# A second DMA queue, issued by ScalarE, and one way of second statistics

### What does this kernel compute?

```python
# x: (4, 4096, 1024) f32; w_lin: (16*31, 1024); weight: (1024, 1024)
def attn(x, w_lin):                       # H=16 heads, K=31 taps, R=64
    w = softmax(einsum('btc,fc->btf', x, w_lin).reshape(B, T, H, K), -1)
    # each row t sums the rows t-30..t of its head, weighted by w[t, h, :]
    we = band(w)                          # (B, H, T, T), 31 diagonals
    return einsum('bhts,bhsr->bhtr', we, heads(x))
def ffn(x, weight, alpha, bias):
    delta = 0.7 * mean(abs(weight))
    wt = where(weight > delta, 1, where(weight < -delta, -1, 0))
    return einsum('bsd,od->bso', x, wt * alpha) + bias
x = x + attn(layernorm(x), w_lin)
x = x + ffn(layernorm(x), weight, alpha, bias)
```

### What was edited?

ScalarE issues the four feed-forward weight loads, the loads of x tiles 8 to 15 and the stores of tiles 0 to 13 with DMA starts of its own. SyncE keeps the rest. The second statistics of tiles 4, 6, 8, 10, 12 and 14, before by `residual`, `stats2` and `aggr2` on VectorE, are now by `residual_sum`, `mean2` and `squares2` like the others'. The calls of all five engines are reordered; `clear_bands` moves to the start of GpSimd's.

```diff
-        def load_wt(q):
-            sync.dma_start(wtf(2 * q, 2),
-                           wt_d[:, 2 * q * C:2 * (q + 1) * C]).then_inc(s_wt[q], 16)
...
-        load_halo(); load_x(0); load_x(1); load_x(2); load_x(3); clear_prefix(); load_wl(0); load_wl(1)
-        load_wl(2); load_wl(3); load_x(4); load_x(5); load_x(6); load_wt(0); load_wt(1); load_wt(2)
-        load_wt(3); stage_write(0); load_x(7); half_shift(0); stage_write(1); stage_read(0)
-        stage_read(1); load_alpha(); load_x(8); stage_write(2); half_shift(1); load_x(9); load_x(10)
-        stage_write(3); stage_read(2); stage_read(3); load_bias(); half_shift(2); half_shift(3)
-        load_x(11); load_x(12); stage_write(4); half_shift(4); half_shift(5); stage_read(4)
-        half_shift(6); stage_write(5); stage_read(5); stage_write(6); half_shift(7); stage_read(6)
-        stage_write(7); load_x(13); half_shift(8); half_shift(9); stage_read(7); stage_write(8)
-        stage_read(8); load_x(14); load_x(15); stage_write(9); store(0); stage_read(9); half_shift(10)
-        stage_write(10); half_shift(11); stage_write(11); stage_read(10); store(1); store(2)
-        stage_read(11); stage_write(12); half_shift(12); half_shift(13); stage_read(12); store(3)
-        store(4); stage_write(13); stage_read(13); stage_write(14); store(5); stage_read(14)
-        stage_write(15); half_shift(14); stage_read(15); store(6); store(7); store(8); store(9)
-        store(10); half_shift(15); store(11); store(12); store(13); store(14); store(15)
+        load_halo(); load_x(0); load_x(1); load_wl(0); load_wl(1); load_x(2); load_wl(2); clear_prefix()
+        load_wl(3); load_x(3); load_x(4); load_x(5); load_x(6); load_x(7); load_alpha(); stage_write(0)
+        stage_write(1); stage_read(0); half_shift(0); half_shift(1); half_shift(2); stage_read(1)
+        stage_write(2); stage_write(3); stage_read(2); stage_read(3); stage_write(4); load_bias()
+        half_shift(3); stage_read(4); half_shift(4); half_shift(5); stage_write(5); stage_read(5)
+        stage_write(6); half_shift(6); half_shift(7); stage_read(6); half_shift(8); stage_write(7)
+        stage_write(8); stage_read(7); stage_read(8); half_shift(9); stage_write(9); stage_read(9)
+        stage_write(10); stage_write(11); stage_read(10); half_shift(10); half_shift(11); half_shift(12)
+        stage_read(11); stage_write(12); stage_read(12); stage_write(13); stage_write(14)
+        stage_read(13); stage_read(14); half_shift(13); half_shift(14); half_shift(15); stage_write(15)
+        stage_read(15); store(14); store(15)
...
         def ln2(i):
-            gpsimd.wait_ge(s_mv2, ON_DVE[i])
-            gpsimd.tensor_scalar(ve2[:, i:i + 1], mv2[:, 2 * i + 1:2 * i + 2], EPS, None, ALU.add)
-            gpsimd.drain()
-            gpsimd.tensor_tensor(rp2[:, i:i + 1], ve2[:, i:i + 1], mhalf[:], ALU.pow)
-            gpsimd.drain()
-            gpsimd.tensor_scalar(rs2[:, i:i + 1], rp2[:, i:i + 1], alphab[:, 0:1], None, ALU.mult)
-            gpsimd.tensor_scalar(nm2[:, i:i + 1], mv2[:, 2 * i:2 * i + 1], rp2[:, i:i + 1],
-                                 nalpha[:, 0:1], ALU.mult, ALU.mult).then_inc(s_ln2, 1)
-
-        def ln2_sum(i):
-            gpsimd.wait_ge(s_sq, ON_ACT[i])
+            gpsimd.wait_ge(s_sq, i + 1)
...
-        def residual(i):
-            vector.wait_ge(s_ag, i + 1)
-            vector.tensor_tensor(xs_t(i), ps_pa[:], xs_t(i), ALU.add).then_inc(s_x1, 1)
...
-        def stats2(i):
-            vector.wait_ge(s_x1, i + 1)
-            vector.bn_stats(st2[:, 12 * i:12 * i + 6], xs_t(i, 0, 512))
-            vector.bn_stats(st2[:, 12 * i + 6:12 * i + 12], xs_t(i, 512, 512)).then_inc(s_st2, 1)
...
-        stats1(0); aggr1(0); stats1(1); stats1(2); aggr1(1); stats1(3); aggr1(2); stats1(4); cast(0)
-        cast(2); cast(4); aggr1(3); cast(6); aggr1(4); stats1(5); row_max(0); aggr1(5); stats1(6)
-        less_max(0); aggr1(6); row_sums(0); stats1(7); reciprocals(0); abs_sum(0); row_max(1); aggr1(7)
-        less_max(1); abs_sum(2); row_sums(1); row_max(2); reciprocals(1); less_max(2); abs_sum(4)
-        abs_sum(6); row_max(3); abs_total(); less_max(3); row_sums(2); delta(); stats1(8); row_sums(3)
-        ternary(0); reciprocals(2); row_max(4); reciprocals(3); aggr1(8); less_max(4); ternary(1)
-        ternary(2); ternary(3); stats1(9); residual_sum(0); row_max(5); mean2(0); aggr1(9); less_max(5)
-        stats1(10); ternary(4); aggr1(10); row_max(6); row_sums(4); less_max(6); reciprocals(4)
-        residual_sum(1); ternary(5); row_max(7); mean2(1); less_max(7); ternary(6); ternary(7)
-        residual_sum(2); row_sums(5); row_max(8); mean2(2); reciprocals(5); less_max(8); stats1(11)
...
+        stats1(0); aggr1(0); stats1(1); aggr1(1); stats1(2); aggr1(2); abs_sum(0); cast(0); cast(2)
+        cast(4); cast(6); stats1(3); aggr1(3); stats1(4); stats1(5); row_max(0); aggr1(4); less_max(0)
+        aggr1(5); stats1(6); stats1(7); row_sums(0); aggr1(6); aggr1(7); row_max(1); reciprocals(0)
+        less_max(1); stats1(8); row_sums(1); aggr1(8); row_max(2); reciprocals(1); less_max(2)
+        abs_sum(2); abs_sum(4); row_max(3); less_max(3); abs_sum(6); row_sums(2); abs_total()
+        reciprocals(2); row_max(4); delta(); less_max(4); row_sums(3); ternary(0); reciprocals(3)
+        residual_sum(0); row_sums(4); row_max(5); mean2(0); reciprocals(4); less_max(5); ternary(1)
+        ternary(2); ternary(3); row_max(6); stats1(9); less_max(6); aggr1(9); residual_sum(1)
+        ternary(4); mean2(1); ternary(5); ternary(6); ternary(7); row_sums(5); row_max(7)
+        reciprocals(5); residual_sum(2); less_max(7); mean2(2); out_half(0, 0); stats1(10)
...
+        def load_wt(q):
+            scalar.dma_start(wtf(2 * q, 2),
+                           wt_d[:, 2 * q * C:2 * (q + 1) * C]).then_inc(s_wt[q], 16)
+
+        def load_late_x(i):
+            if i >= NT - NC8:
+                scalar.wait_ge(s_tern, i - (NT - NC8) + 1)
+            scalar.dma_start(xs_t(i), x_d[i * 128:(i + 1) * 128, :]).then_inc(s_x[i], 16)
+
+        def store_early(i):
+            scalar.wait_ge(s_out, 2 * i + 2)
+            scalar.dma_start(out_d[i * 128:(i + 1) * 128, :], xs_t(i)).then_inc(s_od[i % 4], 16)
...
         def squares2(i):
-            scalar.wait_ge(s_mean, ON_ACT[i])
+            scalar.wait_ge(s_mean, i + 1)
             if i >= 2:
                 scalar.wait_ge(s_t2, i - 1)
             scalar.activation(slot(xn2, i, 2, C), xs_t(i), ACT.Square, bias=nmean[:, i:i + 1],
...
+        preload(); load_wt(0); cast(1); norm1(0); norm_halo(); norm1(1); evac_t1(0); load_wt(1)
+        load_wt(2); load_wt(3); cast(3); cast(5); cast(7); evac_t1(1); abs_sum(1); norm1(2); exps(0)
+        evac_t1(2); norm1(3); norm1(4); exps(1); evac_t1(3); abs_sum(3); abs_sum(5); norm1(5); exps(2)
+        evac_t1(4); abs_sum(7); evac_t1(5); norm1(6); norm1(7); exps(3); evac_band(0, 0); sign(0)
+        exps(4); evac_band(0, 1); sign(1); sign(2); load_late_x(8); sign(3); evac_t1(6); evac_band(1, 0)
+        squares2(0); sign(4); exps(5); evac_band(1, 1); sign(5); sign(6); evac_band(2, 0); evac_t1(7)
+        norm2(0); evac_band(2, 1); sign(7); norm1(8); evac_band(3, 0); evac_t2(0); load_late_x(9)
+        squares2(1); evac_t1(8); load_late_x(10); evac_band(3, 1); norm2(1); evac_band(4, 0)
+        load_late_x(11); load_late_x(12); evac_t2(1); squares2(2); exps(6); evac_band(4, 1)
+        load_late_x(13); norm1(9); exps(7); norm2(2); evac_t1(9); norm1(10); evac_band(5, 0); evac_t2(2)
+        squares2(3); evac_band(5, 1); exps(8); norm1(11); evac_t1(10); load_late_x(14); norm2(3)
+        norm1(12); evac_t1(11); evac_band(6, 0); squares2(4); evac_t2(3); evac_t1(12); store_early(0)
+        exps(9); evac_band(6, 1); norm2(4); exps(10); norm1(13); evac_band(7, 0); evac_t2(4)
+        squares2(5); evac_band(7, 1); load_late_x(15); squares2(6); evac_band(8, 0); norm2(5); exps(11)
+        store_early(1); evac_band(8, 1); evac_t2(5); evac_t1(13); norm1(14); squares2(7); norm2(6)
+        evac_t1(14); evac_band(9, 0); norm1(15); evac_band(9, 1); exps(12); evac_t2(6); exps(13)
+        squares2(8); evac_band(10, 0); evac_band(10, 1); norm2(7); norm2(8); evac_t1(15); evac_t2(7)
+        evac_band(11, 0); exps(14); squares2(9); store_early(2); store_early(3); evac_t2(8)
+        evac_band(11, 1); exps(15); norm2(9); evac_band(12, 0); evac_band(12, 1); squares2(10)
+        squares2(11); evac_band(13, 0); evac_t2(9); norm2(10); norm2(11); evac_band(13, 1)
+        store_early(4); store_early(5); squares2(12); evac_t2(10); evac_band(14, 0); norm2(12)
+        evac_t2(11); store_early(6); store_early(7); evac_band(14, 1); store_early(8); squares2(13)
+        evac_band(15, 0); store_early(9); squares2(14); evac_t2(12); norm2(13); evac_band(15, 1)
+        evac_t2(13); norm2(14); squares2(15); store_early(10); store_early(11); store_early(12)
+        evac_t2(14); norm2(15); evac_t2(15); store_early(13)
...
```

(136 more changed lines are left out.)

### What does the profiler show before the change?

How to read it: one execution, slowest core, us unless ns; L and a number is a source line. 1 busy time by engine, 2 the same in 40 slices (tenths; PEclk the granted TensorE clock), 3 DMA queues, 4 the chain that set the end, 5 groups by cost and what they waited for, 6 DMA issues and landing times.

```text
span 173.9 us, 4012 instructions; the slowest of 8 cores (170.0 to 173.9 us)
## 1 busy us (share of the span) xinstructions
PE 134.7 (77%) x1139; PEld 81.8 (47%) x1154; DVE 127.3 (73%) x219; ACT 108.6 (62%) x155; POOL 107.1 (62%) x159
## 2 busy tenths in 40 slices
PE   0004838557796769589999999979999999999991
PEld 0003223223463545255667575646666665655540
DVE  2383389849989999968897999787797954385431
ACT  0029695849699993546779954997456577616400
POOL 6231545530582748494869798869468897927930
PEclk9999999995579999969999999999999999999998
DMA  4999999985588699345771806795845349912443
GB/s 115 214 297 300 348 332 315 334 313 139 148 152 337 137 250 302 85 122 119 189 193 41 298 4 222 177 303 138 214 188 178 98 108 326 345 47 106 165 171 129
DMA packets 13976, 34.78 MB, mean 200 GB/s; under 512 B 2594, under 2 KB 4130, under 8 KB 13442
## 3 DMA queue, kind: packets, MB, share of 16 engines
q1 hardware_dynamic: 13954, 34.52, 66.0%
HBM read 19.46 MB, written 10.98 MB: 175 GB/s over the span
## 4 chain that ended last, share of the span: by engine, by line
PE 52%; DMA 24%; SPq 8%; issue 7%; DVE 4%; ACT 1%; POOL 1%; DVEq 0%; POOLq 0%; ACTq 0%
PE ps_ff L667 26%; DMA xs<-wt 16%; PE ps_wp L615 9%; PE ps_bt L627 7%; DMA stage<-wn 4%; PE ps_t L653 4%; DMA bn<-stage 4%; PE ps_pa L643 4%; SPq L195 3%; SPq L251 1%; PE ps_t L602 1%; SPq L198 1%; SPq L202 1%; DVE wtern L460 1%; DVE lg L415 1%
## 5 line engine op out<-in xcount | busy, mean ns | idle before, releaser
L667 PE MATMUL ps_ff<-wtern,xn2T 128*128 128x512 bf16 x241 | 56.4, 379 | 1.0 <-issue 0.3
L338 POOL TENSOR_TENSOR xs<-xs,biasb 128x1024 f32<-128x1024 f32 x16 | 37.7, 2369 | 2.4 <-DMA biasb<-bias 2.4
L615 PE MATMUL ps_wp<-wlb,xnT 128*128 128x496 bf16 x128 | 35.0, 424 | 3.4 <-DVE lg L415 3.4
L667 PEld LDWEIGHTS ps_ff<-wtern,xn2T 128*128 128x128 bf16 x256 | 24.8, 98 | 25.1
L434 DVE TENSOR_TENSOR xs<-ps_ff,xs 128x512 f32<-128x512 f32 x32 | 21.8, 685 | 18.3 <-PE ps_ff L667 18.3
L328 POOL TENSOR_TENSOR wn<-ex,recs 128x496 bf16<-128x496 f32 x16 | 19.8, 1241 | 21.6 <-DVE recs L429 21.6
L525 ACT COPY bts<-ps_bt 128x512 f32<-128x512 f32 x32 | 18.8, 588 | 17.4 <-PE ps_bt L627 17.4
L602 PE MATMUL ps_t<-ident,xn 128*128 128x128 f32 x64 | 11.7, 315 | 20.2 <-ACT xn L503 15.6
L627 PE MATMUL ps_bt<-ident,bnz 128*128 128x128 f32 x128 | 22.1, 299 | 5.8 <-DMA bn<-stage 5.0
L627 PEld LDWEIGHTS ps_bt<-ident,bnz 128*128 128x128 f32 x128 | 18.6, 193 | 9.6 <-issue 7.2
L615 PEld LDWEIGHTS ps_wp<-wlb,xnT 128*128 128x128 bf16 x128 | 13.7, 109 | 18.2 <-issue 9.6
(11 more groups left out here) (56 smaller groups left out, 206.6 us busy)
## 6 DMA issues: line engine op xcount, KB each, us to landing
xs<-x SPq DMA_DIRECT2D x16, 512.0 KB, 6.8
out<-xs SPq DMA_DIRECT2D x16, 512.0 KB, 3.7
xs<-wt SPq DMA_DIRECT2D x4, 1024.0 KB, 22.9
bn<-stage SPq DMA_DIRECT2D x64, 64.0 KB, 2.3
xhs<-xn SPq DMA_DIRECT2D x31, 128.0 KB, 3.7
wlf<-wl SPq DMA_DIRECT2D x4, 496.0 KB, 12.1
stage<-wn SPq DMA_DIRECT2D x12, 124.0 KB, 1.9
stage<-wn SPq DMA_DIRECT2D x4, 260.0 KB, 5.3
```

What stands on the lines that cost most here:

```text
L338: gpsimd.tensor_tensor(xs_t(i), xs_t(i), biasb[:], ALU.add).then_inc(s_ba, 1)
L615: mm = tensor.matmul(ps_wp[:, 0:F], xnT[:, at:at + 255:2], wlb[:, cc * F:(cc + 1) * F], start=(cc == 0), stop=(cc == NC8 - 1))
L667: mm = tensor.matmul(ps_ff[hf][:], xn2T[:, at:at + 255:2], wtern[:, cc * C + 512 * hf:cc * C + 512 * hf + 512], start=(cc == 0), stop=(cc ...
```

### How long did it take before?

| what | before |
|---|---|
| time, median of 2 | 176.69 us (176.67 to 176.71) |
| the profiled execution: its own time | 175.41 us |
| its span, the slowest core (all 8) | 173.9 us (170.0 to 173.9) |
| busy: TensorE, VectorE, ScalarE, GpSimd | 134.7, 127.3, 108.6, 107.1 us |
| chain that ended last | PE 52%, DMA 24%, SyncE's issues 8% |
| SyncE's queue | 34.52 MB, 66.0% of 16 DMA engines |

### What was expected?

Bounds: TensorE from about 80 us; before that, the way to the first feed-forward product. 6 us earlier, 2 given back, 1 saved in late holes: 176.7 - 5 = 171.7 us; predicted 172.0 us, range 166.5 to 179.

### What happened to the run time?

Slower: a run takes 5.8% more time than it did.

The change makes the kernel slower: 188.05 us (median of 11 runs, 186.82 to 191.28) against 177.79 us for the kernel before in the same measurements; ratio 1.058, 95% interval 1.053 to 1.062. The forecast was 172.0 us and faster.

The account below looks back on a forecast made before the run.

Parts of the forecast that it names:

- The bytes do not shrink and the loads already fill the DMA engines: Feed-forward weight loads at the start: on their own queue, the last weight lands only 2 to 4 us earlier.
- together the first feed-forward product starts about 6 us earlier: Start of the kernel: earlier weights, shorter small transfers and less VectorE statistics work bring this product about 6 us forward.
- The 7.43 us should fall to some 3: Small softmax-weight write behind x tiles on SyncE's queue, taken as needed before the first feed-forward call: 7.43 to some 3 us.
- The 4.20 us read later may lose 1 to 2: A later small read of 4.20 us, no longer queued behind tiles, may get 1 to 2 us shorter.
- The 1 us to be saved in late holes: Late part of the kernel: 1 us more saved in holes.
- ScalarE's cost: Six square passes, about 7 us, and 26 issues, about 16 us; about five issues, 3 us, in the stretch to 80 us.
- The six squares: Added square passes on ScalarE: six of 1.17 us, about 7 us.
- The 26 issues: DMA issues moved to ScalarE: about 0.6 us each, about 16 us, in order with waits for ternary weights and outputs.
- The gain on VectorE: VectorE drops twelve statistics instructions of 0.69 us, 8.3 us, with one statistics pair less before the last ternary weight.
- The strongest way to the other side: ScalarE's in-order waits and early weight traffic starve TensorE: 4 to 5 us lost, about 181 us; slower given 0.17.

### Why was the prediction wrong?

The main cause: the second queue took the order away from the loads and small transfers. With all transfers on SyncE's one queue, in an order by need, the same new call orders and the same squares took 174.38 us, 0.988 of the kernel before (0.981 to 0.994), where the change as made is at 1.058. With only the weights returned to that queue (and two absolute sums that read them moved to later places) the ratio was 1.017, and in the kernel before, moving nothing but the weights to ScalarE's queue gave 1.043 (1.032 to 1.054). So roughly 4 points lie with the weights and 3 with late tiles and stores (1.017 to 0.988, from separate measurements); the orders with the squares give about 1 back. With the weights still on ScalarE's queue but issued only behind the x tiles the ratio was 1.035 (1.030 to 1.039): the x tiles came early again and the weights late (45.0 us). No run splits the last point into orders and squares, and none tries other places for the late tiles and stores in the changed kernel's order on two queues.

Point by point:

- "The bytes do not shrink and the loads already fill the DMA engines" held: from 10 to 30 us the DMA engines were busy all the time in both kernels (a share of 1.00 to 1.01). What was read from it did not: the last weight landed only 0.7 us earlier (37.2 against 37.9 us), not 2 to 4.
- The step that failed is "together the first feed-forward product starts about 6 us earlier". It started 5.4 us later (73.2 against 67.8 us). I counted what the weights gain and left out what the x tiles lose, a term that I put at nothing. With the DMA engines full, the weights let in early pushed the x tiles back: tile 6, landed at 23.8 us before, came at 36.2 us. On VectorE its statistics stand ahead of the softmax of the first tiles. The first write of softmax weights was issued 12.3 us later (41.8 against 29.5 us) and landed 5.3 us later (43.8 against 38.5 us), and the second write landed 6.6 us later (48.0 against 41.4 us). With the weights moved alone, in the old orders, the tile landed at 31.5 to 33.8 us on the eight cores (before 23.5 to 25.9) and the second write at 42.5 to 45.4 us (before 40.1 to 41.9): the second queue does the damage, and the new orders enlarge it at this place. The Trainium skill, in "DMA: Bandwidth & Descriptors", section "Issuing engines are not separate DMA queues", says that transfers of different issuers run on the same 16 DMA engines and interleave. By that rule the weights could only come early at the cost of the x tiles, and the trace agrees: the weights and the x tiles up to tile 6 were in by 37 to 39 us in both kernels, on every core.
- About half of those 6 us was there to be had, but not from the queue. With the new orders and the weights back on SyncE's queue the first feed-forward product started at 61.3 to 65.5 us on the eight cores, and with one queue for all at 60.9 to 64.4 us, against 64.5 to 69.2 us before.
- "The 7.43 us should fall to some 3" was read at the wrong place. That write is tile 4's, issued at 63.15 us and landed at 70.6 us, when the first feed-forward product had been running since 67.8 us; in TensorE's order its bands stand behind that product, so it could not start it earlier. In the changed kernel tile 4's write took 2.1 us.
- "The 4.20 us read later may lose 1 to 2" failed. The reads in the chain took 4.26 us at 85 us and 5.89 us at 157 us, the latter beside three stores that ScalarE issued from 156.9 us on; the median read took 2.5 us against 2.3 before. The 124 KB writes had a median of 1.8 us against 1.9, but one took 5.56 us at 151 us, right after two such stores:

```profile
149.64 0.86 ACTq L462 DMA_DIRECT2D out<-xs  x2
```

- So the two arrangements differ in this. On one queue a small transfer behind a tile waits for it, as in those 7.43 us behind two tiles, and ahead of two stores four reads took 1.8 to 3.6 us. On two queues it is beside whatever the other engine issues, and the last of four reads took 5.72 us beside two stores. The section "Queues, rings and completion order" of the same page of the Trainium skill says that each DMA engine takes turns between its queues packet by packet; the 5.72 us fit that, though no run here shows the packets.
- The 1 us to be saved in late holes did not come: from 100 to 160 us TensorE was 58.3 us busy of 60, before 58.1. Between 80 and 100 us some 3 us were lost instead (16.3 to 17.5 us busy of 20 on the eight cores, before 19.8 to 20.0).
- ScalarE's cost was right in one half and mis-sized in the other. The six squares were put at 7 us, and ScalarE was 7.0 us busier. The 26 issues were put at 0.6 us each, 16 us in all, though the row they were read from has two of SyncE's in 1.57 us, 0.8 each. On ScalarE those of late tiles and stores took 0.33 to 0.4 us mostly and overlapped its computing, and ScalarE was idle more than before in the stretch to 60 us. Its in-order place did delay x tile 9, which SyncE had issued at 48.2 us: it went out at 70.9 us. Of these 22.7 us about 15 came from the second ternary weight, which it must wait for and which came that much later, and the rest from calls ahead of it. That it cost time is not shown, as the run with one queue issued it at 59.5 to 64.2 us and was the fastest.
- The gain on VectorE was real (127.3 to 119.9 us busy, 7.4 us where 8.3 were expected) and bought nothing at first, as VectorE spent it waiting for tiles.
- The strongest way to the other side, at 181 us, named three things: ScalarE's in-order waits, early weight traffic that delays the first x tiles, and a starving TensorE. The second was the cause, with too small a price, since it stopped at the first tiles: tiles 4, 5 and 6, which landed at 21.0, 22.6 and 23.8 us before, came at 25.9, 30.9 and 36.2 us. ScalarE's in-order waits are not found behind the loss: with the weights back on SyncE's queue, ScalarE's idle time for issues from 80 us on was 0.7 us.

### What carries over to other kernels?

One queue is also an order of priority. Where the DMA engines are full, as here from 10 to 30 us, moving a large load to a second queue does not add bandwidth (341 GB/s between 20 and 30 us, before 327) but takes it from what was ahead, so first list what lands when, and which in-order calls stand behind each landing. Where the second queue carries stores and tiles, look for the small transfers on the critical path that will be in flight beside them. When a change bundles queues and call orders, run the orders on the old queue: here that was the better kernel, 1.2% faster than the one before. And read when a transfer lands, not when it is issued: the first write of softmax weights was issued 12.3 us later but landed 5.3 us later, and with the weights moved alone it was issued at 34.6 to 36.8 us instead of 29.0 to 30.8, and landed at 36.7 to 38.9 us instead of 37.2 to 39.4.

### What did the hardware show that was not expected?

A DMA issue in ScalarE's order can begin before the computing call that stands ahead of it. In the changed kernel the three weight issues behind `evac_t1(0)` began at 17.87 us, while that evacuation started only at 18.96 us (start us, us, engine, line, operation):

```profile
17.82 1.24 ACT L474 ACTIVATE xn<-xs,nm,rs 128x1024 bf16<-128x1024 f32 x1
17.87 1.76 ACTq L452 DMA_DIRECT2D xs<-wt  x3
18.96 0.56 ACT L481 COPY xnT<-ps_t 128x512 f32<-128x512 f32 x1
```

So three issues, 1.76 us together, cost ScalarE's computing little here.

A small write can be held long behind large loads of its own queue. In the kernel before, the first write of softmax weights (260 KB) was issued at 29.5 us, behind the 4 MB of weights on SyncE's queue, and took 9.0 us to land, just behind the last weight (37.9 us); in the changed kernel, with those loads in before it was issued, it took 2.0 us.
